# Layer norm of later tokens beside the first projections, merged router products, a scan lag of 17 ticks and roots by exp of log, in a recurrent block

**Trace summary.** The page is one execution under the profiler, slowest core; times in us unless marked ns, Lnnn a source line. Parts: engine busy times, 40 slices in busy tenths (PEclk is TensorE's granted clock), DMA queues, the critical chain, the costliest instruction groups (busy, mean ns, idle before and its releaser), DMA issues.

```text
span 2682.9 us, 20186 instructions
## 1 busy us (share of the span) xinstructions
PE 2332.9 (87%) x5628; PEld 1003.5 (37%) x5628; DVE 2121.2 (79%) x2579; ACT 1269.1 (47%) x2269; POOL 1999.7 (75%) x869
## 2 busy tenths in 40 slices
PE   8599699999998699999998899999985678888779
PEld 7344243333433243333333333333332233333334
DVE  5222188889887999999999888898888999999911
ACT  3133355555556455555555555555544454444400
POOL 0000198888897799999998898888898999999900
PEclk9799899999998899999999999999997889999999
DMA  7333522222224543333334733333214411112233
GB/s 250 106 115 105 204 74 91 90 95 99 79 79 131 199 175 114 115 114 107 107 101 141 287 102 107 101 115 114 98 62 152 152 63 60 61 62 71 76 122 121
DMA packets 147294, 309.86 MB, mean 115 GB/s; under 512 B 22640, under 2 KB 47472, under 8 KB 143088
## 3 DMA queue, kind: packets, MB, share of 16 engines
q1 hardware_dynamic: 147184, 308.59, 33.8%
HBM read 232.51 MB, written 76.02 MB: 115 GB/s over the span
## 4 chain that ended last, share of the span: by engine, by line
DVE 31%; POOL 25%; PE 22%; issue 10%; ACT 9%; DMA 2%; SPq 1%; DVEq 0%; ACTq 0%; POOLq 0%
POOL hb L1169 14%; DVE da L1032 11%; POOL hb L1157 11%; DVE ps L1061 7%; PE ps L520 6%; DVE hb L1032 5%; ACT da L821 5%; PE ps L617 5%; DVE hb L1049 4%; PE ps L599 4%; PE ps L584 2%; PE da L520 2%; DVE xc L997 2%; ACT L857 1%; PE ps L483 1%
## 5 line engine op out<-in xcount | busy, mean ns | idle before, releaser
L1157 POOL TENSOR_TENSOR hb<-dtu,bb 128x1024 f32<-128x1024 f32 x512 | 1200.1, 2361 | 243.1 <-DVE dtu L1017 243.1
L821 ACT ACTIVATE da<-ndt,aex 128x512 f32<-128x512 f32 x1024 | 683.3, 686 | 1002.7 <-DVE hb L1049 626.8
L1169 POOL TENSOR_TENSOR hb<-hb,cb 128x1024 f32<-128x1024 f32 x352 | 829.4, 2356 | 220.0 <-ACT states L828 155.0
L599 PE MATMUL ps<-hb,idt 128*128 128x512 f32 x1024 | 508.4, 632 | 157.7 <-POOL hb L1169 140.9
L617 PE MATMUL ps<-yb,wo 128*128 128x512 f32 x1024 | 476.6, 620 | 76.6 <-DVE xo L1083 66.4
L1032 DVE TENSOR_TENSOR_SCAN hb<-da,hb 128x512 f32<-128x512 f32 x384 | 453.8, 1210 | 95.6 <-POOL hb L1157 69.3
L1032 DVE TENSOR_TENSOR_SCAN hb<-da,states,hb 128x512 f32<-128x512 f32 x320 | 392.2, 1267 | 16.1 <-ACT da L821 14.0
L1061 DVE TENSOR_TENSOR ps<-ps,hb 128x512 f32<-128x512 f32 x512 | 347.7, 679 | 60.7 <-POOL hb L1169 30.1
L520 PE MATMUL ps<-xn,wx 128*128 128x512 f32 x768 | 354.3, 615 | 21.0 <-issue 12.8
L599 PEld LDWEIGHTS ps<-hb,idt 128*128 128x128 f32 x1024 | 194.5, 198 | 443.9 <-issue 206.3
L520 PE MATMUL ps<-xn,wg 128*128 128x512 f32 x768 | 344.1, 598 | 0.9 <-ACT fo L758 0.9
(11 more groups left out here) (121 smaller groups left out, 1669.3 us busy)
## 6 DMA issues: line engine op xcount, KB each, us to landing
wx<-w_in SPq DMA_DIRECT2D x64, 512.0 KB, 4.0
wo<-w_o SPq DMA_DIRECT2D x64, 512.0 KB, 3.5
wg<-w_g SPq DMA_DIRECT2D x48, 512.0 KB, 3.6
u_d<-uo SPq DMA_DIRECT2D x64, 256.0 KB, 2.0
bb<-bc_d SPq DMA_DIRECT2D x16, 1024.0 KB, 8.8
cb<-bc_d SPq DMA_DIRECT2D x16, 1024.0 KB, 7.7
ui<-u_d SPq DMA_DIRECT2D x64, 256.0 KB, 3.2
sgi<-sg_d SPq DMA_DIRECT2D x64, 256.0 KB, 2.7
```

The lines of the kernel that those rows point to most:

```text
L599: ins = mm(p_y, idt[:], hb[:, q, n, :], start=(q == 0 and n == 0), stop=(q == PE_U[c] - 1 and n == U - 1))
L821: f(da[:, n, :], ndt[:, gs % 2, :], ACT.Exp, scale=aex[:, gs % 2, k:k + 1]).then_inc(act_da, 1)
L1157: nc.gpsimd.tensor_tensor(hb[:, q], w, bb[:, q * U:(q + 1) * U, :], ALU.mult).then_inc(pool_b, 1)
L1169: nc.gpsimd.tensor_tensor(hb[:, q], hb[:, q], cb[:, q * U:(q + 1) * U, :], ALU.mult).then_inc(pool_c, 1)
```

**Timings so far.**

| what | value |
|---|---|
| time, median of 3 runs | 2687.46 us (2682.47 to 2689.71) |
| the profiled execution | 2685.24 us, span 2682.9 us |
| TensorE busy | 2332.9 us (87%) |
| VectorE busy | 2121.2 us (79%) |
| GpSimd busy | 1999.7 us (75%) |
| ScalarE busy | 1269.1 us (47%) |
| chain that ended last | VectorE 31%, GpSimd 25%, TensorE 22%, issue 10%, ScalarE 9% |

**Computes.**

```python
xn = layernorm(x)                                # x: 2048 tokens x 1024, eps 1e-5
# recurrent branch
proj = xn @ W_in.T                               # 2 x 2048 channels
u = silu(causal_conv4(proj[:, :2048]))
ts, Bm, Cm = split(u @ W_x.T, (64, 16, 16))
ts, Bm, Cm = (v * rsqrt(mean(v * v) + 1e-6) for v in (ts, Bm, Cm))
dt = softplus(ts @ W_dt.T + b_dt)
state = state * exp(dt * A) + (dt * u) * B       # per token, 16 states a channel
y = (sum_n(state * C) + u * D) * silu(gate)
s = y @ W_out.T
# router branch, read on every second token (the anchors)
Hf = xn @ W.T + b;  z = xn @ A.T                 # z: rank 32
delta = z[anchors] @ LiMEs.T                     # 8 experts
logits = 0.5 * Hf[anchors, :8] / max|Hf| + 0.5 * delta / max|delta|
probs = softmax(logits)
w = probs * sigmoid((probs - second(probs)) / 0.5);  w /= sum(w) + 1e-9
g = silu(Hf + (z * (repeat(w, 2) @ LiMEs)) @ Bmat * 0.5)
out = x + s * g
```

**Modification.** Only four tiles go through layer norm ahead of the ticks. The other twelve go through it in ticks 0 to 11, one tile a tick; the first eight tiles are written straight to the buffers of chunks 0 and 1, and only the last eight go to DRAM. The z product and the score product become one product of 40 columns, and the score rows are turned in one batch afterwards. The router is spread over ticks 13 to 16. The scan lags 17 ticks. Inverse roots are `exp(-0.5 * log(v))` on ScalarE, with table loads written by hand, in place of a root on ScalarE and a reciprocal on VectorE. The order of DMA issue in tick 16 changes: the `ws` and `u` loads stand ahead of the B and C loads, and `zp` behind them. In every sixteenth tick the normalising of rows, z and dt are ordered anew.

```diff
-LAG = MT + 2
+LAG = MT + 1
@@ sync
+            for t in range(LN):
+                ln_load(t)
...
                 if t == MT:
+                    for s in range(WS):
+                        load_s(s)
+                    load_u(0)
+                    load_u(1)
                     sp.wait_ge(st_bc, 16)
                     for n in range(PB):
                         load_b(0, n)
                         load_c(0, n)
-                    for s in range(WS):
-                        load_s(s)
-                    load_u(0)
-                    load_u(1)
-                if t % MT == 1 and gs > 0 and gs + 1 < XT:
+                    sp.wait_ge(r_zp, 1)
+                    for c in range(2):
+                        sp.dma_start(zp[c], z_t[:, c * T:(c + 1) * T]).then_inc(ld_zp, 16)
+                    for c in range(2, NC):
+                        sp.dma_start(zp_d[c], z_t[:, c * T:(c + 1) * T]).then_inc(st_zp, 16)
+                if t % MT == 0 and gs > 0 and gs + 1 < XT:
                     c = (gs + 1) // MT
                     sp.wait_ge(st_bc, 16 * (c + 1))
@@ tensor
+            def ln_turned(t):
+                pe.wait_ge(ln_norm, t + 1)
+                if t > 1:
+                    pe.wait_ge(ln_tc, t - 1)
+                for k in range(KH):
+                    ins = nc.tensor.transpose(p_tr[t % 2][k // 4][:, (k % 4) * P:(k % 4 + 1) * P],
+                                              lnn[t % 2][:, k * P:(k + 1) * P], idt[:])
+                ins.then_inc(ln_tr, 1)
             def ln_z_h(t):
...
                 for k in range(KH):
-                    mm(ps[4][0:RANK, 0:P], art[:, k, :], lnt[t % 2][:, k, :], start=(k == 0), stop=(k == KH - 1))
-                for k in range(KH):
-                    ins = mm(ln_sc[t % 2], lnt[t % 2][:, k, 1:P:2], w8t[:, k, :], start=(k == 0), stop=(k == KH - 1))
+                    ins = mm(p_zh, awt[:, k, :], ln_to(t)[:, k, :], start=(k == 0), stop=(k == KH - 1))
...
+            for t in range(LN):
+                ln_turned(t)
                 if t > 0:
                     ln_z_h(t - 1)
...
                 if t < MT:
                     x_first(t)
                     x_second(t)
                     if t > 0:
                         rows_of(t - 1)
+                    if t + LN < TT:
+                        ln_turned(t + LN)
+                    if t + LN - 1 < TT:
+                        ln_z_h(t + LN - 1)
+                    if t == TT - LN + 1:
+                        scores()
+                elif t == MT:
+                    rows_of(t - 1)
+                    x_first(t)
+                    mean_squares(0)
+                    x_second(t)
+                    z_of(0)
+                    mixes()
+                    feed_forward(t, 0)
+                    feed_forward(t, 1)
+                    gate0(t)
+                    gate_part(t, 0)
+                    gate_part(t, 1)
                 elif t < XT:
-                    if t > MT:
-                        z_of(t - MT - 1)
+                    if t % MT > 0:
+                        z_of(t - MT)
                     x_first(t)
                     if t % MT == 0:
                         rows_of(t - 1)
                     x_second(t)
-                    sums(gs, 0)
                     if t % MT == 0:
                         mean_squares(t // MT - 1)
+                    sums(gs, 0)
                     if has_f(t):
                         feed_forward(t, 0)
+                        if t % MT == 0:
+                            z_of(t - MT)
                         sums(gs, 1)
                         feed_forward(t, 1)
@@ scalar
             def roots(c):
                 act.wait_ge(pe_ms, c + 1)
-                f(ssn[c % 2], p_ms[0:SS, :], ACT.Sqrt, bias=eps[0:SS, 1:2]).then_inc(act_rms, 1)
+                f(p_ms[0:SS, :], p_ms[0:SS, :], ACT.Ln, bias=eps[0:SS, 1:2]).then_inc(act_rms, 1)
+                act.wait_ge(act_rms, 2 * c + 1)
+                f(p_ms[0:SS, :], p_ms[0:SS, :], ACT.Exp, scale=-0.5).then_inc(act_rms, 1)
@@ vector
-            def norm(c, part):
-                if part == 0:
-                    dve.wait_ge(act_rms, c + 1)
-                    v.reciprocal(ssn[c % 2], ssn[c % 2]).then_inc(dve_ssn, 1)
-                else:
-                    dve.wait_ge(dve_ssn, 2 * c + 1)
-                    v.tensor_tensor(ssn[c % 2], ssn[c % 2], ssr[:], ALU.mult).then_inc(dve_ssn, 1)
+            def norm(c):
+                dve.wait_ge(act_rms, 2 * c + 2)
+                v.tensor_tensor(ssn[c % 2], p_ms[0:SS, :], ssr[:], ALU.mult).then_inc(dve_ssn, 1)
...
+            for t in range(MT):
+                if t + LN + 1 < TT:
+                    ln_norm_of(t + LN + 1)
+                if t + LN + 2 < TT:
+                    ln_stats(t + LN + 2)
+                if t == MT - 1:
+                    router_mask()
+                for k in range(1, K_CONV):
+                    conv(t, k)
...
+                    if rows and q == 3:
+                        norm(t // MT - 1)
+                    if q == (5 if rows else 3) and gs + 1 < XT:
                         neg_dt(gs + 1)
-                    if q == 4:
-                        if gs + 1 < XT:
-                            dt_u(gs + 1)
+                    if q == (6 if rows else 4) and gs + 1 < XT:
+                        dt_u(gs + 1)
...
-                    if q == 6 and t % MT == 0 and t <= XT:
-                        norm(t // MT - 1, 0)
-                        norm(t // MT - 1, 1)
```

More of the change, by code:

```diff
@@ L102, in lagged @@
 def lagged(t):
-    return LAG <= t < XT
+    return MT <= t < XT
 def n_halo(t):
@@ L339, in _ @@
             load_x(1)
[L340 to L353, removed]
+            for t in range(LN):
+                sp.wait_ge(ln_norm, t + 1)
+                ln_load(t + LN)
             for t in range(TICKS):
-                gs, no, j = t - LAG, (t - OLAG) // 2, t % 2
+                gs, no, j = t - LAG, (t - OLAG) // 2, (t - OLAG) % 2
                 slot = 0 <= gs < XT
@@ L438, in _ @@
                     sp.wait_ge(pe_f, n_f(t if t < 2 * MT else t - 1))
+                    for h in range(2):
+                        sp.wait_ge(ln_st[h], 16 * TT // 4)
+                    sp.wait_ge(st_zp, 16 * (NC - 2))
                     load_xn(t // MT + 1)
@@ L453, in _ @@
                         load_rest(no)
[L454 to L465, removed]
+                    if j == 0:
+                        sp.wait_ge(pe_o, 2 * no + 1)
+                    else:
+                        sp.wait_ge(pe_o, 2 * no + 2)
+                    if no + 1 < NC * OT:
+                        load_o(no + 1, j)
+                        if j == 0 and no % OT == OT - 1:
+                            load_y(no // OT + 1, 0)
                     if j == 0 and no % OT == 0 and no > 0:
@@ L486, in ln_z_h, with scores @@
                 ins.then_inc(ln_zh, 1)
[L488 to L496, removed]
+            def scores():
+                pe.wait_ge(ln_z, TT)
+                pe.wait_ge(ln_tc, TT)
+                for t in range(TT):
+                    anchors = slice(t * P + 1, (t + 1) * P, 2)
+                    mm(p_sc[0][:, t, :], h_t[:, anchors], idt[RANK:RANK + E, RANK:RANK + E], start=True, stop=True)
+                    ins = mm(p_sc[1][:, t, :], z_t[:, anchors], limett, start=True, stop=True)
+                ins.then_inc(r_pe, 1)
@@ new lines, in mixes @@
+            def mixes():
+                pe.wait_ge(r_dve, 4)
+                for t in range(TT):
+                    ins = nc.tensor.transpose(p_mix[t // 8][0:E, (t % 8) * NA:(t % 8 + 1) * NA], rt(5)[:, t, :], idt[0:NA, 0:NA])
+                ins.then_inc(r_pe, 1)
+                pe.wait_ge(r_act, 3)
+                for h in range(2):
+                    ins = mm(p_mix[h][0:RANK, :], limet, w_t[:, h * T:(h + 1) * T], start=True, stop=True)
+                ins.then_inc(r_pe, 1)
+            pe.wait_ge(s_const, 16 * 6)
@@ L703, in _, with ln_root @@
                 ins.then_inc(ln_tc, 1)
+            def ln_root(t):
+                c = t % 2
+                act.wait_ge(ln_var, t + 1)
+                f(std[:, c:c + 1], mv[:, c, 1:2], ACT.Ln, bias=eps[:, 0:1]).then_inc(ln_std, 1)
+                act.wait_ge(ln_std, 2 * t + 1)
+                f(std[:, c:c + 1], std[:, c:c + 1], ACT.Exp, scale=-0.5).then_inc(ln_std, 1)
+            nc.scalar.preload_act_table_set("natural_log_exp_and_others")
+            ln_root(0)
+            for t in range(LN):
+                ln_root(t + 1)
+                ln_copy(t)
@@ new lines, in _ @@
+                if t == MT:
+                    raw_rows(0)
+                    nc.scalar.preload_act_table_set("natural_log_exp_and_others")
+                    roots(0)
+                    act.wait_ge(r_dve, 3)
+                    f(rt(3), rt(0), ACT.Exp, scale=-2.0).then_inc(r_act, 1)
+                    x_in(t)
+                    z_first(0)
+                    z_second(0)
+                    z_third(0)
```

(151 more changed lines are left out.)

255 lines of the change are left out of this document (95 added, 160 removed).

**Effect.** Run time went down by 2.4%.

The changed kernel takes 2624.64 us (median, 2621.94 to 2632.68) against 2688.59 us for the kernel before on the same chip (2682.47 to 2691.34): ratio 0.9762, 95% interval 0.9735 to 0.9788. The forecast was 2623 us, from 2598 to 2656. On a second chip the same comparison gave 2630.49 against 2693.20 us, ratio 0.9771 (0.9746 to 0.9797). Executions of the changed kernel on one chip lie up to 14 us apart, those of the kernel before up to 24, and the profiled ones are not the median ones: 2685.24 us before and 2632.68 us after, so that the two profiles are 52.6 us apart and the medians 64.0.

What follows compares the result with a forecast made beforehand. The prediction took TensorE to bound the kernel where the change acts. From 2687 us it took 72 us gained by the end of tick 16 and added 8 us lost at three chunk boundaries: about 2623 us, range 2598 to 2656.

Steps and rivals of the forecast that it cites:

- TensorE bounds the stage: Before the scan: TensorE limits layer norm and projection ticks; a projection tick costs 6.87 plus 0.86 us, a merged norm tile about 2.9.
- 47 us at the start of tick 16: Norm beside projections, batched scores and router beside matmuls let tick 16 start near 195 us, where it stood at 242.
- 72 us by the end of tick 16: Only tick 16 stands before the scan, about 29 us products plus 27 for the rest, ending near 251 us against 323.
- 8 us given back at the three chunk edges: With lag 17 a new chunk's rows, roots, B, C loads and dt must be ready in one tick; loss about 8 us.
- The roots: At chunk boundaries the 3.3 us reciprocal and the root's table loads go, but dt comes two units later; no separate sum.

**Why the prediction was right, and where it was lucky.**

The main cause of the 64 us (2688.6 to 2624.6): TensorE comes to the first scan tick in which it has all its work 61 us sooner, at 262.1 us instead of 323.0. Of these 61 us, 42 are work that it no longer does ahead of that point: one tick of 29 us of TensorE work, which moved beside the scan, and the separate score products. The other 19 are idle time. Before, TensorE idled mainly in the router's long chain of small steps and the store and reload of its result, zp (the rows that the feed-forward product reads), where it was busy for 7.6 of 34 us, and in a wait of 17 us for `ws`; after, it waits 14 us for zp and 4.6 for `ws`. In the following "lead" is how many us sooner a scan tick's dt product starts than in the kernel before.

Parts of the change were put back alone, on two chips:

| put back in the changed kernel | lead lost in the first chunk | time, against the changed kernel |
|---|---|---|
| norm of all sixteen tiles in front | none | 0 to 3 us less |
| router in front too | 19 us | 15 us more than the row above |
| scores as products of their own | 11 to 13 us | 3 to 5 us more, not clear of the noise |
| lag of 18 ticks, with the old order of output quarters | 27 to 29 us | 7 to 9 us more, not clear of the noise |
| root and reciprocal for the B, C and dt rows | none | 17.4 us more |

Router, scores and lag are 57 to 61 of the 67.5 to 69.4 us of lead in the first chunk. The rest, the order of the loads in tick 16 among it, was not put back alone.

**That TensorE bounds the stage: right.** With an extra group of 0.91 us for each norm tile tick 16 came 12.6 us later. With the gate product moved into TensorE's wait in tick 16 the scan started within 1 us of where it had, yet every later tick of the first chunk came 7.9 us sooner. The first scan tick starts 107 us sooner than before and the second only 67.5 us: the 40 us between are a scan that waits for TensorE.

**47 us at the start of tick 16: 43.5 measured, and from the place the sum gave.** The sum was: ticks with a norm tile 10.6 us (10.67 measured), first projection near 30 us (27.4), tick 16 near 195 us (198.4). It counted the norm on TensorE wherever it stood. All sixteen norm tiles put back in front, with the rest kept, gave 2631.3 us where the changed kernel would take 2632 to 2634: laying the norm beside the projections is worth nothing, because TensorE is the limit in both places. With the router put in front as well the kernel took 2646.1 us. Part of that is a longer wait in tick 16, 23.9 us for zp against 15.6, which an earlier load might have spared; that was not run.

**72 us by the end of tick 16: too many.** TensorE came to tick 17 at 262.1 us and not at 251. The waits and router products in tick 16 were put at 27 us and were about 35; the largest is the 14 us for zp, a load of 64 KB that took 10.7 us behind 8 MB of B and C. Of the old path the sum took 18.5 us as a wait for `ws`, which is the time of the load; TensorE stood 17.0. The lead was 61 us there, and 67.5 us at the second scan tick.

**8 us given back at the three chunk edges: the reason was wrong, and the loss was larger.** The prediction feared that the rows, B, C and dt of a new chunk would come late in the same tick. Across the edges themselves the lead did not fall (from 67.3 to 67.9 us, 65.3 to 69.6, 51.2 to 55.7). What came was a wait for y, the gated result of the scan that the output product reads: an output tile now does three of its four quarters in its first tick, where it did one, and at the first tile of a chunk the third quarter needs a half of y whose load is issued only in that tick. TensorE waits 4.6 us at the first edge and 10.5 us at the second. With this quarter a tick later the loss of 8 us between the ticks 30 and 35 of the scan shrank to 2. The kernel took 17.7 us less, of which 7 can be followed in the trace to this wait. The late dt is seen too (GpSimd waits 5.6 us for it at the second edge), but within two ticks the lead is back. A further 6 to 9 us went in the third chunk, see below; by the last scan tick 12 to 17 us were given back.

**The roots: the step that was undersized.** The prediction let the reciprocal's 3.3 us go into the same 8 us and gave it no sum. Put back alone, root and reciprocal cost 17.4 us: nothing in tick 16, but 5.2, 9.2 and 5.5 us at the three edges. At the second edge TensorE stood 10.2 us for the normalised rows instead of 1.8. The shorter lag and the new roots belong together: over the three edges the new roots are worth 22 us of lead with lag 17 (changed kernel against old roots), while with lag 18 (that kernel with new roots, against the kernel before with the old) it is 6, with whatever else differs between those two. At the second edge two table loads of 1.28 us each stand around the old root on ScalarE, and none at the log and exp that replace it. By the Trainium skill (ScalarE: Activation LUTs, What ACT_TABLE_LOAD costs) a table load takes about 1283 ns; the trace agrees. By the Trainium skill (ScalarE: Activation LUTs, Table sets: the hidden batching unit) natural log and exp share one set; the trace agrees, with no load between or around the two.

**Why it came out at 2624.6 for 2623: partly luck.** The sum was 2687 - 72 + 8. The profiles have 67.5 us of lead in the first chunk where 72 were forecast, and 12 to 17 given back where 8 were, so both terms were too favourable; with 67.5 and 11.6 the sum is 2631, and the profiled execution took 2632.7 us. The median came out lower than that execution, and the median before (2688.6) above its profiled one (2685.2). The same distance lies between lead and time for the lag: going back to 18 ticks took 27 to 29 us from the lead in the first chunk, but at the end the kernel was only 7 to 9 us slower, 2641.0 us. One cause is the wait for y, which the old order of quarters lacks; with it gone lag 17 ends 65 us ahead against 45.

What stays open is the third chunk. There scan ticks 38, 40 and 42, and in the second profile 44 too, take 39.1 us in the changed kernel, and 36 to 38 us in the profiles of six kernels that also lag 17 ticks (one tick of 39.0 apart), one of which differs from it only in the order of two products in tick 16. This makes 6 to 9 us, and it enters every comparison with the changed kernel's profile above. In the longer ticks the granted clock of TensorE is down while its sums are in the chain; whether this belongs to the kernel or to the two executions that were profiled, each the slowest of its set, was not found.

**What to carry to other kernels.**

Work of the bounding engine gained nothing here by being laid beside other work of the same engine; what gains is to lay a long chain of small steps, in which that engine idles, beside it. When a pipeline is shortened by one stage, look at every load that was issued a stage ahead: one that now stands in the tick of its use becomes a wait, and chains that had a tick of slack (here the reciprocal of 3.3 us) begin to cost, 5 to 9 us at an edge here. When the bounding engine waits for a small load behind large ones, give it other work first (this took 7.9 us off the first chunk here), or issue the load earlier (not run here). To see what paces a stage, compare the starts of one instruction tick by tick; the first start alone (107 us here) says little. And look at the spread of the executions before a forecast that hits within 2 us is taken as proof of its terms.

**What the runs showed of the hardware.**

- The granted clock was down after TensorE had been partly idle, and the products that followed took longer. With the router in front TensorE was busy for 5.4 of 15.6 us, at a granted clock of 0.50, and the projection that followed took 9.52 us instead of 7.06. The Trainium skill (TensorE: Matmul & The Clock Gate, What's actually happening) has two levels, 1.2 and 2.4 GHz, the lower after idling; that stretch agrees, with the lower level, 0.50 of full speed. Short dips also stand in the longer scan ticks; that they are what makes them longer is not shown. The windows of the changed kernel in a tick of 39.1 us, then in the same place (counted from its end) of the next, of 36 us:

```profile
1820.00:1824.00 4.00, 1.90 (x4) 0.93 (x5) 3.97 (x5) 3.45 (x8) 4.00 (x2) 0.90 0.58 152
1824.00:1828.00 4.00, 4.00 (x7) 1.67 (x7) 4.00 (x5) 3.38 (x8) 4.00 (x3) 0.67 0.52 187
...
1856.00:1860.00 4.00, 1.89 (x5) 0.93 (x6) 4.00 (x5) 3.17 (x8) 4.00 (x2) 1.00 0.81 280
1860.00:1864.00 4.00, 4.00 (x11) 1.83 (x10) 3.42 (x4) 4.00 (x10) 4.00 (x3) 1.00 0.00 1
```

The same 1.9 us of work in 4 is followed once by a clock of 0.67, with 7 products in 4 us, and once by full speed, with 11.

- A reciprocal of 96x512 f32 on VectorE takes 3.3 us, where a product of that shape took 0.69 us at its quickest and 1.5 at the median.
- A load of 64 KB with 8 MB of broadcast loads ahead of it landed after 10.7 us. TensorE waited 14.0 us for it.
